# Idle matmuls in TensorE's waits, and fourteen ahead of the first load

### What was edited?

The string `TENSOR` gets 117 characters `f`. Without them it is the same string as before. `f` is a new stream, `idling`: each of its steps is one matmul of the zeroed tile `idle` (128 x 128 stationary, 256 columns moving, float16) into a bank that nothing reads. `UNUSED[i]` names that bank: each step of a tile that frees or claims banks sets it while the program is built, with `None` where no bank of the tile is free. An idle step waits for nothing.

The `f` stand in 31 groups, in this order: ten in three groups ahead of the contexts' projections; 18 in eight groups from there to the first L668; none in the first expert block; 52 in sixteen groups from tile 1's first L399 behind that block to tile 1's last L527; 24 in one group right behind that, ahead of tile 1's L399 on `zs`; 13 in three groups up to the first L635 of the second expert block; none in the rest of it.

Ahead of the merged order TensorE gets fourteen matmuls of 512 columns on `idle` into tile 0's bank b. They wait for one semaphore, `idle_filled`, which a memset of `idle`, now VectorE's first instruction, raises. The semaphore takes the place of the unused `rows_done`.

```diff
+WARM = 14
@@
 TENSOR = (
-    "000c1d00cd10c0d0101ww010000101110www1010110w01w10wwwg10011000010100010001100h0100010010011000011110110000111110110110111"
-    "11111011000101010010110101100111001111101g0000001001h10110101110111010110101")
+    "0fff00ffffc1d0fff0cd10cf0d010ff1wffffw01ff000fffff01ff011f1f0www1010110w01w10wwwg10011000010100010001100h010001001001100"
+    "001111011000011111011011011111111011000fff1ff010ff1ffffff0fff0f101101fff01ffff1f00ffff1fff1ffffff10fff0ffff1ffffff11f1ff"
+    "ffffffffffffffffffffff1ffff01ffffffg00fff00001001h10110101110111010110101")
@@
+            def idling():
+
+                while True:
+                    i = 0 if UNUSED[0] else 1
+                    mm(at_bank(UNUSED[i], i, TWO, TWO), idle[:, 0:P], idle[:, 0:TWO], start=True, stop=True)
+                    yield
@@ one of some 20 such lines
                 last.then_inc(*pe_did[i].done(f"s{a}"))
+                UNUSED[i] = "c"
                 yield
@@
-            merge(pe, {"0": tile(0), ..., "w": shared()}, TENSOR)
+            pe.wait_ge(idle_filled, 1)
+            for _ in range(WARM):
+                mm(at_bank("b", 0, 0, BANK), idle[:, 0:P], idle[:], start=True, stop=True)
+            merge(pe, {"0": tile(0), ..., "w": shared(), "f": idling()}, TENSOR)
@@ VectorE, ahead of its first wait
+            v.memset(idle[:], 0.0).then_inc(idle_filled, 1)
```

More of the change, by code:

```diff
@@ L115 @@
 TABLE = ["natural_log_exp_and_others"]
+UNUSED = [None] * TILES
 class Signal:
@@ L139, in merge @@
     for name in streams:
-        assert next(streams[name], "ended") == "ended", name
+        assert name == "f" or next(streams[name], "ended") == "ended", name
 def y_home(f, e):
@@ L298, in build @@
         wmix32_in = [sem(f"wmix32_in{n}") for n in loads]
-        filled, rotated, masked, rows_done = sem("filled"), sem("rotated"), sem("masked"), sem("rows_done")
+        filled, rotated, masked, idle_filled = sem("filled"), sem("rotated"), sem("masked"), sem("idle_filled")
         hi_by_pool = Signal(sem("wmix_hi_by_pool"), parts0)
@@ L423, in single @@
                     transpose(at_bank("x", i), xs[:, i]).then_inc(*pe_did[i].done("x2T"))
+                    UNUSED[i] = "a"
                     yield
@@ L435, in single @@
                 last.then_inc(*pe_did[i].done(f"v{a}"))
+                UNUSED[i] = "b" if a and i else None
                 yield
@@ L454, in single @@
                 last.then_inc(*pe_did[i].done(f"o{a}"))
+                UNUSED[i] = "x"
                 yield
@@ L483, in mha @@
                     mm(at_bank("c", i), xT[:, i], weight("m2q"), start=True, stop=True).then_inc(*pe_did[i].done("m2.qt"))
+                UNUSED[i] = "b" if m else "c"
                 yield
@@ L499, in mha @@
                         open_scores(g)
+                    UNUSED[i] = None
                     yield
@@ L637, in mixture @@
                         last.then_inc(*pe_did[i].done(f"1.down{n}"))
+                    if (kind, n) == ("down", (PAIRS0, E)[f] - 1):
+                        UNUSED[i] = "a"
                     yield
@@ L672, in shared @@
                     yield
-            merge(pe, {"0": tile(0), "1": tile(1), "c": context(0), "d": context(1), "g": gating(0), "h": gating(1), "w": shared()}, TENSOR)
+            pe.wait_ge(idle_filled, 1)
+            for _ in range(WARM):
+                mm(at_bank("b", 0, 0, BANK), idle[:, 0:P], idle[:], start=True, stop=True)
+            merge(pe, {"0": tile(0), "1": tile(1), "c": context(0), "d": context(1), "g": gating(0), "h": gating(1), "w": shared(), "f": idling()}, TENSOR)
         @block.scalar
```

### Where does the old version spend its time?

The page is one execution under the profiler, slowest core; times in us unless marked ns, Lnnn a source line. Parts: engine busy times, 40 slices in busy tenths (PEclk is TensorE's granted clock), DMA queues, the critical chain, the costliest instruction groups (busy, mean ns, idle before and its releaser), DMA issues.

```text
span 130.6 us, 3291 instructions; the slowest of 8 cores (126.5 to 130.6 us)
## 1 busy us (share of the span) xinstructions
PE 108.8 (83%) x1214; PEld 88.9 (68%) x1214; DVE 85.4 (65%) x285; ACT 56.7 (43%) x161; POOL 52.9 (40%) x89
## 2 busy tenths in 40 slices
PE   0186997969999999999999878987892699999950
PEld 0073874745768899999979745854471499999940
DVE  0147559664736846463868557838847599999992
ACT  3003121522425678974658355155490531634210
POOL 8100369999500798999545300001011157000011
PEclk9999999976999999999999996896555556999999
DMA  3359999999930000000000000000000000000001
GB/s 75 105 102 277 299 302 312 347 327 344 391 148 0 3 5 3 5 0 0 5 0 0 5 0 8 0 0 3 0 5 0 0 0 0 0 5 3 5 0 40
DMA packets 2480, 10.19 MB, mean 78 GB/s; under 512 B 408, under 2 KB 1056, under 8 KB 1568
## 3 DMA queue, kind: packets, MB, share of 16 engines
q1 hardware_dynamic: 2176, 9.68, 23.1%
q10 hardware_dynamic: 288, 0.30, 1.0%
HBM read 9.84 MB, written 0.13 MB: 76 GB/s over the span
## 4 chain that ended last, share of the span: by engine, by line
PE 73%; DVE 11%; DMA 8%; issue 2%; ACT 1%; POOL 1%; POOLq 0%; SPq 0%; DVEq 0%
PE bank L399 8%; PE bank L402 8%; PE bank L404 7%; PE bank L403 7%; PE bank L635 6%; PE bank L621 6%; PE bank L527 6%; DMA watt<-in_watt 5%; PE bank L407 4%; DMA head<-in_head 4%; PE bank L511 3%; PE bank L668 3%; PE bank L410 2%; DVE probs L941 2%; DVE mx L939 2%
## 5 line engine op out<-in xcount | busy, mean ns | idle before, releaser
L403 PE MATMUL bank<-x,wmix 128*128 128x128 f16 x128 | 25.0, 228 | 0.0
L404 PE MATMUL bank<-x,wmix 128*128 128x128 f16 x128 | 25.0, 228 | 0.0
L402 PE MATMUL bank<-x,wmix 128*128 128x128 f16 x128 | 25.0, 228 | 0.0
L1165 POOL TENSOR_TENSOR wmix<-wmix 128x512 f16<-128x512 f32 (+1 forms) x24 | 23.8, 996 | 0.9
L1183 POOL TENSOR_TENSOR rstd<-ve,half 128x1 f32<-128x1 f32 x8 | 4.7, 590 | 47.2 <-DVE ve L855 47.2
L1179 POOL TENSOR_TENSOR h<-h 128x256 f16<-128x256 f32 x16 | 10.6, 670 | 14.2 <-ACT h L779 14.1
L402 PEld LDWEIGHTS bank<-x,wmix 128*128 128x128 f16 x128 | 13.5, 105 | 0.4
L403 PEld LDWEIGHTS bank<-x,wmix 128*128 128x128 f16 x128 | 13.1, 102 | 0.3
L404 PEld LDWEIGHTS bank<-x,wmix 128*128 128x128 f16 x128 | 13.2, 103 | 0.0
L997 DVE SCALAR_TENSOR_TENSOR ys<-bank,gates,ys 128x128 f32<-128x128 f32 x30 | 9.8, 344 | 3.1 <-PE bank L621 2.7
L770 ACT ACTIVATE h<-bank 128x256 f32<-128x256 f32 x16 | 6.1, 384 | 11.5 <-PE bank L404 11.5
(11 more groups left out here) (189 smaller groups left out, 251.4 us busy)
## 6 DMA issues: line engine op xcount, KB each, us to landing
wmix<-in_wmix SPq DMA_DIRECT2D x7, 1024.0 KB, 16.9
watt<-in_watt SPq DMA_DIRECT2D x1, 900.0 KB, 19.4
watt<-in_watt SPq DMA_DIRECT2D x1, 584.0 KB, 6.9
watt<-in_watt ACTq DMA_DIRECT2D x1, 256.0 KB, 5.2
watt<-in_watt SPq DMA_DIRECT2D x1, 256.0 KB, 6.0
head<-in_head SPq DMA_DIRECT2D x1, 192.0 KB, 5.0
cs<-in_ctx SPq DMA_DIRECT2D x1, 128.0 KB, 3.5
out<-head SPq DMA_DIRECT2D x2, 64.0 KB, 1.6
```

The source lines that it names most:

```text
L402: mm(out, left(0), right(0), start=first, stop=False, skip_group_check=check)
L403: mm(out, left(0), right(1), start=False, stop=False, skip_group_check=check)
L404: return mm(out, left(1), right(0), start=False, stop=last, skip_group_check=check)
L1165: g.tensor_tensor(wmix[:, 1, at], wmix32[:, at], wmix[:, 0, at], ALU.subtract).then_inc(*lo_by_pool.done(n))
```

### How long did it take before?

| | us |
|---|---|
| median of the two runs | 132.94 |
| the profiled execution | 132.41 |
| its span on the slowest core (core 5) | 130.6 |
| spans of the eight cores | 126.5 to 130.6 |
| TensorE busy on core 5 | 108.8 |
| VectorE busy on core 5 | 85.4 |

### Did it help?

Faster: a run takes 5.7% less time than it did.

The changed kernel takes 125.62 us (median of 11 runs, 125.40 to 126.04). Beside it the kernel before takes 133.04 (10 runs, 132.53 to 134.62). The ratio is 0.9428, with a 95% interval of 0.9395 to 0.9461: faster by 5.7%. The profiled execution is at the median, 125.62 us with a span of 123.8. Against the profiled execution of before (132.41 with 130.6) the time and the span both fall by 6.8 us. The forecast was 127.4, in a range of 125.3 to 131.0; the result lies 0.3 us above the lower end.

The account below looks back on a forecast made before the run. TensorE is the fullest engine, its clock down where it waits and in the cold front. 1.5 + 1.3 + 0.8 + 2.5 - 0.6 = 5.5 us takes 132.9 to 127.4 us, range 125.3 to 131.0.

Parts of the forecast that it names:

- part 1: Start to 17.91 us: the fourteen matmuls raise the clock for core 5's projections; gain 1.5 us, between 0 and 2.3.
- part 2: Front, 17.91 to 33.00 us on core 5: idle matmuls keep the clock up; gain 1.3 us, read from warm core 4.
- Part 3: 78 to 84 us: clock kept up, 5.62 us on core 5 against 4.82 on warm core 4; gain 0.8 us.
- part 4: 89 to 104 us: TensorE's 6.57 us in the chain of waits, times 0.4; gain 2.5 us, bounds 1.2 and 3.3.
- part 5: 104 us to the end: the clock is worth nothing there; gain 0, at most 0.5 us.
- the four ahead of the step at 88.50: Four idle matmuls ahead of the L399 at 88.50, which had no idle time before it; cost 0.4 us on the path.
- The long group: Ahead of the L399 at 101.53: 24 idle matmuls, 2.9 us against 2.89 idle, a fit without margin; cost 0.
- the 13.8 us of part 2: Sign of being right: 13.8 us between the two L399 of part 2.
- the clock, the 0.45, 4.8, 12.5 and 26.4 us: Signs: clock 1.00 from about 7 us; L416 in 0.45; part 3 in 4.8; L407 to first L402 12.5; 26.4 to end.
- the time would go to others: Rival, chance 0.18: clock kept, but the time goes to others; 2.3 us gained, 130.6 us.
- The slower side: Rival, chance 0.12: zeros do not raise the clock, or it falls between 89 and 98 us; 139 us, or 136.
- The lower clock in dense stretches: Rival, chance 0.02: more work costs full clock where TensorEs are dense, 33.00 to 78.13 us; up to 30 us more.

Follow-up runs that it names:

- warm_only: Changed kernel with the fourteen matmuls but none of the 117 idle ones: 131.0 us, ratio 0.9789 to the kernel before.
- trim11: Against trim, eleven matmuls ahead of the first load instead of fourteen: 128.17 us, no ratio given.
- double24: Changed kernel with 48 idle matmuls in the long group instead of 24, one execution: 128.18 us.
- f_only: Changed kernel with the 117 idle matmuls but without the fourteen: 125.98 us, ratio 0.9489 to the kernel before.
- warm7: Changed kernel with seven matmuls ahead of the first load instead of fourteen: 126.08 us, ratio 0.9431 to the kernel before.
- no24: Changed kernel without the long group of 24 idle matmuls, one execution: 126.03 us.
- changed_again: The changed kernel once more with no edit, six executions beside trim11: 126.01 us, ratio 0.9463 to the kernel before.
- late_only: Changed kernel without the fourteen and with only the 89 idle matmuls behind the first expert block: 129.54 us, ratio 0.9756 to the kernel before.
- front_only: Changed kernel with the fourteen and only the 28 idle matmuls ahead of the first expert block: 128.38 us, ratio 0.9668 to the kernel before.
- half_cols: Changed kernel with each of the 117 idle matmuls streaming 128 columns instead of 256, one execution: 125.69 us.
- trim: Changed kernel with thirteen idle matmuls fewer, six in the front and seven later: 125.22 us, ratio 0.938 to the kernel before.

### Why was the prediction right, and where it was off?

The mechanism is the one forecast: no clock level below the upper one after the first microseconds, and the stretches shorten where TensorE's steps lie in series with the other engines'. The total was 1.3 us short on the span: part 1 gave 1.8 more than forecast, part 2 0.5 less. The other 0.5 of the 1.8 us between 127.4 and 125.62 is the step from the profiled execution to the median, which was 0.5 before and is 0 now. That the time fell into the range is in part luck: had part 2 brought what was forecast, it would have been about 125.1, under the range's lower end.

**Part 1 was mis-sized: 1.5 forecast, 0 to 2.3 as its bounds, 3.34 measured.** It has two pieces. From the first L417 to the step of 17.91 the changed kernel takes 3.27 us instead of 5.67: 2.40, all of the upper bound. I had marked it down because the clock might be lost while TensorE waits. In the full kernel it is not: the ten idle matmuls and the real steps fill 2.14 of the 2.30 us ahead of the projections. Without the ten, in warm_only, one core of eight loses it there, and that core is the slowest. The other piece I had set to 0: from the first step to the first L417 the time falls from 6.45 to 4.32, which outweighs the first step's delay of 1.19 by 0.94. I held that `watt` would bound it; but in this execution it had landed on core 2 by 11.30, before TensorE asked, and on core 5 of before it landed just ahead of 12.24. When it lands differs from core to core: core 3 of trim11 waited for it until 11.85, and core 1 of double24 until 12.20. So the 0.94 needed an earlier landing as well as warmer steps, and how much of it is the load's luck is open.

**The cause inside part 1 was put on the wrong edit.** I gave the 1.5 to the fourteen. f_only shows that without them it is nearly all there, and warm_only that the fourteen alone bring it on seven cores: either suffices on most cores, and the sum had priced only one. Their own price is visible: they end after 5.7 to 7.3 us on the eight cores, where f_only starts its first steps at 4.1 to 5.4. I had core 5 stay the slowest for its loads; it is core 2, whose clock comes up late, at 6.8 us. On core 4 it comes up later still, at 7.1, and both reach the step of 17.91 at 14.57; what sets core 2 behind is told under part 2. Whether the fourteen make it less likely that a core misses the clock is not shown: with the full front, f_only has none of them and lost it in none of four executions, and warm7 has seven and lost it in two of four. Where trim11 loses it the load is late too, so the few executions of each kernel do not settle which number is safe.

**The rule on the start.** From 12.24 to 17.91 the cold clock cost core 5 2.40 of 130.6 us, 1.8%, and up to 3.34, 2.6%, with what lies ahead of 12.24. The prediction held the 18 us of cold time against the rule, but a penalty is what the cold time costs and not how long it is. The Trainium skill (page "TensorE: Matmul & The Clock Gate", section "Part 1: The HAM clock gate (the "warmup" mystery)") says under 1% of a typical kernel's span; the trace does not agree for this kernel, and the measurement decides. With the three later dips, filling the waits was worth 5.7% of the time.

**Part 2** gave 0.58 of a net 1.1. Against the 13.79 us of the warm core the changed kernel's core 2 takes 0.72 more. The idle matmuls cost 0.11 of it, within the 0.2 I had for such groups. The other 0.6 is a cost that the warm core of before happened not to have. VectorE and GpSimd on core 2 and core 4 of the changed kernel, in order of time:

```profile
23.36 1.15 POOL L1196 TENSOR_TENSOR wmix<-wmix 128x512 f16<-128x512 f32 x1
23.67 0.93 DVE L892 TENSOR_SCALAR head<-ys,mv,rstd 128x128 f32<-128x128 f32 x1
24.75 0.30 PE L402 MATMUL bank<-head 128*128 128x128 f32 x1 [0.61 <-DVE head L892]
```

```profile
22.99 1.15 POOL L1196 TENSOR_TENSOR wmix<-wmix 128x512 f16<-128x512 f32 x1
23.67 0.55 DVE L892 TENSOR_SCALAR head<-ys,mv,rstd 128x128 f32<-128x128 f32 x1
24.37 0.30 PE L402 MATMUL bank<-head 128*128 128x128 f32 x1 [0.23 <-DVE head L892]
```

On both cores L892 ends some 0.1 us after GpSimd's split of the weights, whatever the split's start: 0.93 us on core 2 and 0.55 on core 4, whose split began 0.37 us earlier. Five cores with the same groups and the clock up throughout, each with its L892 beside that split, give the price:

| core | L892, us | between the two marks of part 2, us |
|---|---|---|
| core 7 of no24 | 0.34 | 13.90 |
| core 4 of the changed kernel | 0.55 | 14.13 |
| core 2 of changed_again | 0.70 | 14.27 |
| core 2 of the changed kernel | 0.93 | 14.51 |
| core 0 of changed_again | 1.29 | 14.87 |

Each microsecond of L892 is a microsecond of the stretch. Where the split starts later the next VectorE step meets it: on core 3 of changed_again L892 takes 0.34 us, the copy L1150 behind it 1.20 instead of the 0.44 of core 7 of no24, and the stretch is 14.53. The splits go by the loads of the weights, the step by TensorE, so an earlier step can meet a split it missed before. Reading the stretch from another core left out such a shift of the meeting. No run moved the split alone, so this rests on the rows of these cores.

**Part 3** gave 0.80 of 0.8, **part 4** 2.63 of 2.5, **part 5** 0.0 of 0, and the four ahead of the step at 88.50 cost 0.46 of 0.4. The rule that a cold microsecond of TensorE on the path is worth 0.4 us held in part 4, where no core of before had shown it. The medians of late_only and front_only agree with the split by time.

**The long group** was priced right at 0 and reasoned too tightly. Its 24 take some 2.6 us and not 2.9, as an idle matmul costs 0.107 (0.110 in double24, 2.63 for 24) and not 0.12; the row's 2.79 has the last one's way to its end in it.

**A sign of being wrong that did show.** The prediction named real steps starting the moment an idle matmul ends. They do, at 79 to 98 us behind most groups, and the chain of the page passes through the idle matmuls for 8% of the span and through the fourteen for 5%. So the filling is not free. The ledger has its price where it can be told apart, 0.11 and 0.46 us, and half_cols gets 0.26 us back in one stretch. Of the other signs the 13.8 us of part 2 missed; the clock, the 0.45, 4.8, 12.5 and 26.4 us came.

**The rivals.** That the time would go to others fell by the ledger: nothing of parts 3 and 4 was given back. The slower side needed the clock down at 89 to 98 us, where it is 1.00. Where it does fall near there, in no24, the loss is 0.5 us and not 6, for it comes back after 3.4 us. The lower clock in dense stretches: from 15 to 117 us all eight cores of the changed kernel were granted 1.00, with TensorE busy for 98 of the 102 us, and real numbers in the idle matmuls leave the time at 125.71. The Trainium skill (page "TensorE: Matmul & The Clock Gate", section "Part 1: The HAM clock gate (the "warmup" mystery)") tells of a limit to 13/16 of the clock once three cores of a die run dense matmuls; no trace here shows that level.

**What stays open.** How much of part 1 is the load's arrival. Whether trimming only the seven late idle matmuls and keeping the front full beats the changed kernel: by trim's stages it might give 0.2 us, less than its runs can tell apart. No version here clearly beats it.

### What carries over to other kernels?

When cores of one profile differ, look for one whose clock stayed up in the stretch: its time between the same two steps prices the cold clock there (part 3: 0.80 of 0.8), if no wait on another engine differs too (part 2: 0.6 us off). Where none did, take TensorE's pieces of the chain times the ratio of the same instruction at both levels. When the slowest core is the metric, keep filler ahead of late loads generous, as a missed clock on one of eight cores cost 2 to 3 us in warm7, trim and trim11, and keep it out of places where the next step waits for nothing, as each there costs its full 0.1 us.

### What did the runs show of the hardware?

Fourteen back-to-back matmuls of 512 columns take 0.43 us each until the clock rises, and when it rises differs between cores of one execution: 3.97 to 7.09 us, though all eight start them at 1.18 to 1.19 us. Then the clock stays up for 116 us. Half the columns in each idle matmul held it on six cores of eight. And a VectorE step of 128 columns took 0.34, 0.55, 0.70, 0.93 or 1.29 us, by how much of a 1.15 us GpSimd step with 512 columns it met: in each case it ended about 0.1 us behind that step.
